# Moving small steps between the engines of a two-layer kernel: a root and a routing to GpSimd, 1-wide products to ScalarE and GpSimd, statistics per chunk, fillers in pairs

## The chip, the cores and the metric

The kernel runs on the 8 NeuronCores of one Trainium2 chip, two cores to each of four sequences. Every core works alone, with five engines: TensorE (PE in the rows, PEld its weight loads), VectorE (DVE), ScalarE (ACT), GpSimd (POOL) and the DMA queue engine (SP). The metric is the device time of the slowest core, in microseconds (us).

## What is computed

Two layers on x of 4 x 1024 x 128, in float32. Cut to what matters here:

```python
x = L0_attn_x
xn = layernorm(x)
x = x + timemix(xn) + moe0(xn)          # a recurrence over tokens with a 64x64 state per head; 8 experts, top 2
xn = layernorm(x)
x = x + window_attention(xn) + moe1(xn)  # 16 heads, window 64; one shared and 8 routed experts, top 2

# timemix: S is updated per token by decay, a rank-one correction and v k^T; then
y = wkv7(r, w, k, v, a, b)
yg = (yg - mean) / sqrt(var + eps)       # group norm per head (64 channels)
out = ((yg * gamma + beta + bonus) * g) @ oW.T

# moe1: the two largest of 8 logits
w = softmax([top1, top2]); out = sum_e gate[e] * (silu(x @ W1[e]) @ W2[e])
```

## The kernel before

**Tokens and chunks.** A core holds a window of 8 chunks of 128 tokens: four of its past (tile T = 0) and four of its own (T = 1). Past tokens serve the state alone; full outputs are made for chunk 3 (`FIRST`) and chunks 4 to 7, five "full" chunks. The second layer treats them in two parts: chunks 0 to 2 of the five (`ENDS[0] = (0, 3)`) and the last two.

**One list of steps.** `schedule()` writes out one order of steps by hand, and each engine walks the same list and does its own share of each step, strictly in order; engines meet through semaphores. So if an instruction waits, everything that stands behind it on its engine waits too. The products of the first layer's experts ("hid", "gate", "out") are independent of the recurrence and are strewn between its steps by `filler(n)`, to give TensorE work while other engines finish something. A "hid" or "gate" filler with number 3 or above (`SPLIT_FROM`) is made of two rounded parts of its weights: ScalarE rounds (`w_hi`, L968), GpSimd subtracts (`w_lo`, L839), `AHEAD` products before the product itself.

**The levels.** Within a chunk the recurrence is a triangular matrix A of 128x128 per head and per kind (slots 0 to 3 of `A[:, u]`), built by halving: level L in 1, 2, 4, ..., 64 writes the blocks that join two neighbours of L tokens, and level 0 is the diagonal. A step `("lev", L, pair)` is the products on TensorE into two banks of PSUM (one for each head, 16 matmuls for a pair of chunks); `("grow", L, T)` multiplies the decays of L tokens into `ra` (GpSimd, L864 to L867) and `bk` (VectorE, L1334) before the next level's products; `("keep", L, pair)` moves the wanted elements from the bank into A. For L from 1 to 16, `early_level` does this on VectorE with one COPY_PREDICATED of 128x512 (L1236) for each of the two banks; from 32 (16 in chunk 3) ScalarE copies whole blocks (L953). In level 0, ScalarE copies the whole bank (L1028) and GpSimd cuts all that is above the diagonal with one `affine_select` (L845).

**Own tile.** For T = 1 there are four banks in a level: those of `one` = (c40, c41), which hold chunks 4 and 5, and of `two` = (c60, c61), chunks 6 and 7. The order of this stretch (84 to 139 us) is: filler, level 0 of both pairs, then level by level: `lev one`, `lev two`, `grow`, the V half of one step of the inverse of tile 0 (`inv`), `keep one`, one or two fillers, the D half of the inverse, `keep two`. After that come `turn 1` (transposes, L1690), `tok 1` and the chain over the chunks.

**Banks.** PSUM has eight banks; `psum_plan` gives them out in turn, in the order of the list, and a product waits until its bank's last user is taken. In the kernel before, lev2 of `two` is in banks 3 and 4, which lev1 of c40 and c41 held before. Since the plan follows the list, another order of steps is another use of the banks.

**End of layer 0.** Step X, U, S, Y of a chunk are its short products; `gn` takes the statistics of the three chunks of part 0 on VectorE after Y5 (L1447, L1451), ScalarE takes the root, VectorE the reciprocal (L1458), and GpSimd four operations over all three chunks (L675 mean, L683 scale, L687 gate, L689 addition). The transposes `zT` (L1834) wait for the last of them.

**Layer 1.** The experts' h1, hid1, y1 and sum1 run for part 0 and part 1; the attention (sc, pt, av, ctx) is strewn in between. In every second step GpSimd splits a stretch of weights (`f1`, L899 and L901). `ln1 1` takes the layer norm's variance of the last two chunks on VectorE, `ln1_root 1` the square root on ScalarE (L1085), `ln1_norm 1` the reciprocal (L1163) and the scaling (L1166) on VectorE. `logit1` finds the two largest logits on VectorE; `route1` is one Exp on ScalarE (L986) and nine instructions on VectorE (L1192 to L1208), which end in the weights of the experts. `hid1` is L1506, `sum1` L1525; `pt` copies the transposed probabilities (L1498).

## Time and profile before

| | us |
|---|---|
| median of 3 runs | 309.64 (308.61 to 310.40) |
| the profiled execution's own time | 310.59 |
| its span on the slowest core (core 0) | 308.4 |
| spans of the eight cores | 304.0 to 308.4 |
| TensorE / VectorE / ScalarE / GpSimd busy on core 0 | 278.5 / 182.8 / 136.5 / 128.4 |
| mean granted TensorE clock, cores 0 to 3 / 4 to 7 | 0.969 / 0.974 |

The profiled execution took 0.95 us more than the median of the three runs, and 2.2 us more than its own span. TensorE does nearly all there is to do in time (90%); its idle time, some 30 us, and the stretches in which its granted clock is below 1.00 are what a change of order can win or lose. "1.00" is the level of 2.4 GHz; a mean of 0.5 over a stretch is 1.2 GHz throughout.

### The profile page before, as it was taken

To read this page: it belongs to the slowest core of one execution; us is meant where nothing else is said; L and a number is where in the kernel's file an instruction comes from. 1 tells how busy PE (TensorE), PEld (TensorE's weight loads), DVE (VectorE), ACT (ScalarE), POOL (GpSimd) and SP (SyncE) were. 2 spreads that over 40 slices of the span, in tenths; PEclk is the share of its full clock that TensorE was granted. 3 is DMA by queue.
4 is the path that set the end of the run, shared out by engine and by line. 5 is a ranking of instruction groups with operands and counts; after the bars stand their busy time and mean duration, and the time that the engine had idled before them with its cause. 6 is when DMAs were issued, how large, how long until landed. Compare 5 with 4: busy or idle time off the path is not lost. (4 is left out here: it accounts for less than half of the span.)

```text
span 308.4 us, 7541 instructions; the slowest of 8 cores (304.0 to 308.4 us)
## 1 busy us (share of the span) xinstructions
PE 278.5 (90%) x2836; PEld 228.9 (74%) x2836; DVE 182.8 (59%) x441; ACT 136.5 (44%) x325; POOL 128.4 (42%) x202
## 2 busy tenths in 40 slices
PE   6899899999988688979999997989959979999995
PEld 5434474558866577869888887868858969899994
DVE  4463676677657967623443363755954574667563
ACT  2434826358683211185224131464837442646340
POOL 7339747653747333416830005632312242423320
PEclk9999989999999979989999999899979999999999
DMA  6920000000000000000000005650000000000000
GB/s 157 327 100 0 3 1 0 3 0 3 2 0 2 0 2 3 3 2 3 2 2 2 0 3 192 231 191 2 2 0 4 0 0 2 19 2 3 0 2 17
DMA packets 3074, 9.95 MB, mean 32 GB/s; under 512 B 224, under 2 KB 1760, under 8 KB 2784
## 3 DMA queue, kind: packets, MB, share of 16 engines
q1 hardware_dynamic: 3040, 9.48, 9.4%
q8 instruction: 23, 0.38, 0.5%
q14 instruction: 11, 0.09, 0.1%
HBM read 9.22 MB, written 0.26 MB: 31 GB/s over the span
## 5 line engine op out<-in xcount | busy, mean ns | idle before, releaser
L1556 PE MATMUL bank<-experts,hid 128*128 128x128 f32 (+1 forms) x416 | 53.2, 294 | 6.6 <-DVE hid L1506 3.3
L1556 PEld LDWEIGHTS bank<-experts,hid 128*128 128x128 f32 (+1 forms) x416 | 48.8, 202 | 9.6 <-issue 8.2
L1556 PE MATMUL bank<-x_parts,F_parts 128*128 128x256 f32 (+1 forms) x270 | 52.3, 327 | 0.7 <-POOL F_parts L839 0.7
L1556 PEld LDWEIGHTS bank<-x_parts,F_parts 128*128 128x128 f32 x270 | 37.2, 190 | 6.9 <-issue 4.1
L1138 ACT ACTIVATE act<-bank 128x512 f32<-128x512 f32 x36 | 21.6, 613 | 24.3 <-PE bank L1556 23.9
L1556 PE MATMUL bank<-ra,bk 64*128 64x128 f32 (+1 forms) x292 | 23.0, 296 | 7.1 <-DVE A_layer L1236 4.5
L1556 PEld LDWEIGHTS bank<-ra,bk 64*128 64x128 f32 x292 | 19.9, 200 | 8.8 <-issue 7.4
L1506 DVE SCALAR_TENSOR_TENSOR hid<-act,bank 128x512 f32<-128x512 f32 x36 | 24.3, 680 | 1.9 <-ACT act L1138 1.7
L1124 ACT ACTIVATE bk<-bank,neg_max 128x128 f32<-128x128 f32 x64 | 17.4, 383 | 13.8 <-DVE neg_max L1488 13.8
L899 POOL CAST F_parts<-mix_chain 128x512 fp32r<-128x512 f32 x12 | 7.3, 611 | 37.9 <-issue 35.5
L939 ACT ACTIVATE xd_inv<-bank 128x512 f32<-128x512 f32 (+1 forms) x12 | 7.2, 597 | 33.7 <-PE bank L1556 33.7
L1236 DVE COPY_PREDICATED A_layer<-level_mask,bank 128x512 f32<-128x512 int32 (+1 forms) x28 | 21.6, 842 | 0.0
L939 ACT ACTIVATE mix_chain<-bank 128x128 f32<-128x128 f32 (+1 forms) x25 | 8.1, 341 | 24.4 <-PE bank L1556 24.4
L864 POOL TENSOR_TENSOR ra<-ra,block_decay 128x256 f32<-128x256 f32 x6 | 6.5, 1088 | 27.3 <-PE bank L1556 27.3
L1488 DVE TENSOR_REDUCE neg_max<-bank 128x4 f32<-128x512 f32 x16 | 10.3, 685 | 10.5 <-PE bank L1556 10.5
L1334 DVE TENSOR_TENSOR bk<-bk,block_decay 128x512 f32<-128x512 f32 x12 | 8.9, 741 | 12.1 <-PE bank L1556 12.1
L901 POOL TENSOR_TENSOR F_parts<-mix_chain,F_parts 128x512 fp32r<-128x512 f32 x12 | 15.3, 1278 | 1.0
L899 POOL CAST F_parts<-xd_inv 128x512 fp32r<-128x512 f32 x6 | 3.7, 612 | 27.7 <-issue 27.7
L1525 DVE SCALAR_TENSOR_TENSOR A_layer<-bank,A_layer 128x128 f32<-128x128 f32 x32 | 9.7, 343 | 9.1 <-PE bank L1556 9.1
L1556 PE MATMUL bank<-xd_inv,A_layer 64*64 64x64 f32 x352 | 14.1, 224 | 0.8 <-DVE A_layer L1236 0.5
L1556 PEld LDWEIGHTS bank<-xd_inv,mix_chain 64*64 64x64 f32 x352 | 12.1, 134 | 3.5 <-ACT xd_inv L939 2.4
L1556 PE MATMUL bank<-xd_inv,mix_chain 64*64 64x64 f32 x352 | 13.8, 221 | 0.6 <-ACT xd_inv L939 0.6
(234 smaller groups left out, 584.9 us busy)
## 6 DMA issues: line engine op xcount, KB each, us to landing
experts<-in_W SPq DMA_DIRECT2D x3, 768.0 KB, 13.2
experts<-in_F SPq DMA_DIRECT2D x1, 2304.0 KB, 10.3
mix_chain<-in_F SPq DMA_DIRECT2D x1, 1024.0 KB, 7.6
pack_proj<-in_pack_proj SPq DMA_DIRECT2D x1, 804.0 KB, 9.4
xd_inv<-in_F SPq DMA_DIRECT2D x1, 768.0 KB, 6.8
x_tile<-in_x SPq DMA_DIRECT2D x2, 256.0 KB, 3.7
mix_chain<-in_F SPq DMA_DIRECT2D x1, 512.0 KB, 5.5
pack_mix<-in_pack_mix SPq DMA_DIRECT2D x1, 485.0 KB, 7.2
```

The lines of the kernel that those rows point to most:

```text
L864: pool.tensor_tensor(v, v, dv[:, :, 0:1].broadcast_to([P, G, L]), ALU.mult).then_inc(*makes(f"grown{T}"))
L899: pool.tensor_copy(hi, F1_of(n, n + 1)).then_inc(*makes("F1_rounded"))
L901: pool.tensor_tensor(lo, F1_of(n, n + 1), hi, ALU.subtract).then_inc(*makes("F1_split"))
L939: act.activation(dst, src, ACT.Copy).then_inc(*takes(name))
L1124: ins = act.activation(prob[:, n % 2, i, cols(u)], bank(f"sc{n}_{i}")[:, cols(u)], ACT.Exp, bias=neg_max[:, n % 2, i, u:u + 1])
L1138: act.activation(act0[:, i % 3, :], bank(f"h1_{i}")[:], ACT.Tanh, scale=0.5).then_inc(*makes("tanh_done"))
L1236: ins = dve.copy_predicated(dst, mask, src)
L1334: dve.tensor_tensor(v, v, dv[:, :, 1:2].unsqueeze(1).broadcast_to([P, 2, G, L]), ALU.mult).then_inc(*makes(f"grown{T}"))
L1488: dve.tensor_reduce(neg_max[:, n % 2, i, :], bank(f"sc{n}_{i}")[:].rearrange("p (u s) -> p u s", u=QUAD), AX.X, ALU.max, negate=True).then ...
L1506: dve.scalar_tensor_tensor(out=hid1[:, e % 4, 2 * (j % 2):2 * (j % 2) + 2, :].rearrange("p k t -> p (k t)"), in0=act0[:, i % 3, :], scalar ...
L1525: ins = dve.scalar_tensor_tensor(out=acc1[:, b, :], in0=bank(f"y1_{e}")[:, cols(b - b0)], scalar=comb[1][:, b, n - 1:n], in1=acc1[:, b, :] ...
L1556: return pe.matmul(dst, lhsT, rhs, start=start, stop=stop, skip_group_check=onto)
```

## The change

Six edits. Line numbers of the kernel before are those of the rows.

1. **Fillers.** `AHEAD` 3 in place of 2, and a "hid" filler (from number 3 on) always takes its "gate" with it; the next call gives one less.
2. **1-wide products (levels 0 and 1 of the own tile).** Level 1 comes first: ScalarE copies the whole bank into the 512 odd columns (8 slots of 64), and GpSimd's `affine_select` zeroes all but the wanted element in each column. Level 0 comes second, and VectorE writes the diagonal alone with COPY_PREDICATED. The order of the products of both levels, and with it the banks, changes too. Tile 0 keeps the old way.
3. **Group norm of part 0.** The statistics of the first two chunks are taken before Y5; the third chunk's scaling, gate and addition go to VectorE (`gn_own`), so that GpSimd's four operations are two chunks wide.
4. **Root of the last two chunks' layer norm** on GpSimd (`pow` to -0.5 and one Newton step, five operations of 128x2), no square root on ScalarE and no reciprocal on VectorE.
5. **route1** on GpSimd: ScalarE gives tanh of half the gap in place of Exp; VectorE keeps the two comparisons (now in `logit1`), GpSimd does two, two and one operations.
6. One more constant (`minus_half`) among GpSimd's attention constants.

```diff
-AHEAD = 2
+AHEAD = 3
...
+    owed = 0
     def filler(n):
-        taken = []
-        while n:
+        nonlocal owed
+        taken, owed, n = [], max(owed - n, 0), max(n - owed, 0)
+        while n > 0:
             taken.append(fill.pop(0))
             n -= taken[-1][0] not in ("w_hi", "w_lo")
+            if n == 0 and taken[-1][0] == "hid" and taken[-1][1] >= SPLIT_FROM:
+                owed, n = 1, 1
         return taken
...
-    for L, n in zip([0] + LEVELS, [LEVELS[1], None, *LEVELS[2:], None]):
-        s += [("lev", L, one), ("lev", L, two)]
-        if L:
-            s.append(("grow", L, 1))
+    for L, n in zip(LEVELS, [*LEVELS[1:], None]):
+        if L == LEVELS[0]:
+            s += [("lev", 1, one), ("lev", 0, one), ("keep", 1, one), ("lev", 1, two), ("lev", 0, two), ("grow", 1, 1), ("keep", 1, two)]
+        else:
+            s += [("lev", L, one), ("lev", L, two), ("grow", L, 1)]
         s += [("inv", 0, n, "V")] if n else []
-        s.append(("keep", L, one))
-        s += filler(2 if L in LEVELS[:2] else 1) if L < LEVELS[-1] else []
+        s.append(("keep", L if L > 1 else 0, one))
+        s += filler({1: 2, 2: 2, 4: 2}.get(L, 1)) if L < LEVELS[-1] else []
         s += [("inv", 0, n, "D")] if n else []
-        s.append(("keep", L, two))
+        s.append(("keep", L if L > 1 else 0, two))
...
@@ gpsimd, step @@
+                if kind == "keep" and arg[0] == 1 and arg[1][0] in TILE_GROUPS[1]:
+                    for g in arg[1]:
+                        pool.wait_ge(*is_taken(f"lev1_{g}"))
+                        v = second(A[:, units(g)].rearrange("p u s t -> p (u s) t"), 1)
+                        pool.affine_select(out=v, in_=v, compare_op=ALU.is_equal, fill=0.0, base=0,
+                                           pattern=[[0, v.shape[1]], [-2, HALF], [0, 1]], channel_multiplier=1).then_inc(*makes("diagonal_cut"))
...
+                if kind == "ln1_root" and arg[0] == 1:
+                    pool.wait_ge(*made("norm_var1", 2))
+                    pool.tensor_tensor(r, var, minus_half[:, lo:hi], ALU.pow).then_inc(*makes("root_step"))
+                    pool.wait_ge(*made("root_step", 1))
+                    pool.tensor_tensor(t, r, r, ALU.mult).then_inc(*makes("root_step"))
...
+                    pool.tensor_tensor(var, r, t, ALU.mult).then_inc(*makes("norm_rstd1"))
+                if kind == "route1":
+                    pool.wait_ge(*made("top_exp1", p + 1))
+                    for j, sign in enumerate((-1.0, 1.0)):
+                        ins = pool.tensor_scalar(top_w[:, j, b], top_exp[:, b], 0.25 * sign, 0.25, ALU.mult, ALU.add)
...
+                    for j in range(2):
+                        ins = pool.tensor_tensor(hot[:, j, b], hot[:, j, b], top_w[:, j, b].unsqueeze(2).broadcast_to([P, nb, NE]), ALU.mult)
...
+                    pool.tensor_tensor(comb[1][:, b], hot[:, 0, b], hot[:, 1, b], ALU.add).then_inc(*makes("comb_ready1"))
@@ scalar, step @@
+                if kind == "keep" and arg[0] == 1 and arg[1][0] in TILE_GROUPS[1]:
+                    for g in arg[1]:
+                        act.wait_ge(*is_filled(f"lev1_{g}"))
+                        dst = second(A[:, units(g)].rearrange("p u s t -> p (u s) t"), 1)
+                        act.activation(dst, bank(f"lev1_{g}")[:, 0:n * HALF].rearrange("p (s g t) -> p s g t", s=n, t=1), ACT.Copy).then_inc(*takes(f"lev1_{g}"))
@@ vector, step @@
+                        if arg[0] == 0 and g in TILE_GROUPS[1]:
+                            dve.wait_ge(*is_filled(f"lev0_{g}"))
+                            dve.wait_ge(*made("diagonal_cut", CUT_ORDER.index(g) + 1))
+                            dve.copy_predicated(dst, ident[:].bitcast(I32).unsqueeze(1).broadcast_to([P, n, P]),
+                                                bank(f"lev0_{g}")[:, 0:n * P].rearrange("p (s t) -> p s t", s=n)).then_inc(*takes(f"lev0_{g}"))
...
+                if kind == "gn_own":
+                    dve.wait_ge(*made("gn_scale", 1))
+                    for u in range(2 * f, 2 * f + 2):
+                        ins = dve.tensor_scalar(y[:, u, :], y[:, u, :], gn_mom[:, u, 0:1], gn_rstd[:, u:u + 1], ALU.subtract, ALU.mult)
...
+                    dve.tensor_tensor(ym, ym, g_tok[:, f, :], ALU.mult).then_inc(*makes("z_own_step"))
...
+                    dve.tensor_tensor(ym, ym, z_add[:, f, :], ALU.add).then_inc(*makes("z_own_step"))
```

In the new list of steps the banks fall so: lev1 of `one` in 5 and 6, lev0 of `one` in 7 and 0, lev1 of `two` in 1 and 2, lev0 of `two` in 3 and 4, and from level 2 to 16 each level has `one` in 1 and 2 and `two` in 3 and 4.

## Rows read from the trace of the kernel before

**Rows 1.** The page: busy time of each engine.

```profile
PE 278.5 (90%) x2836; PEld 228.9 (74%) x2836; DVE 182.8 (59%) x441; ACT 136.5 (44%) x325; POOL 128.4 (42%) x202
```

**Rows 2.** Waits of TensorE, core 0: in total, times, longest.

```profile
PE bank L1556 <- DVE A_layer L1236: 5.0, 6, 2.7
PE bank L1556 <- DVE hid L1506: 3.3, 2, 2.9
PE bank L1834 <- POOL mix_chain L689: 1.3, 1, 1.3
```

**Rows 3.** Timeline of TensorE, level stage: start, us, what, [idle before, releaser].

```profile
97.71 1.18 PE L1556 MATMUL bank<-ra,bk 64*128 64x128 f32 x16 [0.78 <-POOL ra L866]
99.48 1.18 PE L1556 MATMUL bank<-ra,bk 64*128 64x128 f32 x16 [0.59 <-DVE A_layer L1236]
...
108.74 3.29 PE L1556 MATMUL bank<-ra,bk 64*128 64x128 f32 x32 [2.65 <-DVE A_layer L1236]
```

**Rows 4.** Windows of core 0: PE, PEld, DVE, ACT, POOL busy (x instructions), PEclk.

```profile
108.70:112.50 3.80, 3.76 (x42) 3.57 (x44) 1.22 (x2) 0.00 (x0) 0.15 (x1) 0.58 0.02 4
190.00:196.00 6.00, 5.81 (x37) 5.32 (x36) 4.10 (x13) 0.99 (x4) 3.78 (x4) 0.72 0.87 341
225.70:229.20 3.50, 3.42 (x18) 3.45 (x19) 0.92 (x3) 0.28 (x1) 0.00 (x0) 0.56 0.00 0
```

**Rows 5.** Timeline of GpSimd, core 1: the mask of levels 1, 2 and 32.

```profile
3.63 0.65 POOL L755 TENSOR_SCALAR_AFFINE_SELECT level_mask<-level_mask 128x64 f32<-128x64 f32 x1
...
5.07 0.46 POOL L755 TENSOR_SCALAR_AFFINE_SELECT level_mask<-level_mask 128x64 f32<-128x64 f32 x1
...
8.44 0.24 POOL L755 TENSOR_SCALAR_AFFINE_SELECT level_mask<-level_mask 128x64 f32<-128x64 f32 x1
```

**Rows 6.** Timeline of core 0 around level 0 of the own tile.

```profile
91.89 2.06 ACT L1028 ACTIVATE A_layer<-bank 128x512 f32<-128x512 f32 x4
...
92.55 1.23 POOL L845 TENSOR_SCALAR_AFFINE_SELECT A_layer<-A_layer 128x512 f32<-128x512 f32 x2 [4.09 <-ACT A_layer L1028]
...
96.36 1.29 POOL L866 TENSOR_TENSOR ra<-ra,decay 128x256 f32<-128x256 f32 x1
```

**Rows 7.** Timeline of VectorE, two banks: level 1, then level 4.

```profile
96.88 2.46 DVE L1236 COPY_PREDICATED A_layer<-level_mask,bank 128x512 f32<-128x512 int32 x2
...
113.56 1.29 DVE L1236 COPY_PREDICATED A_layer<-level_mask,bank 128x512 f32<-128x512 int32 x2
```

**Rows 8.** GpSimd by form: group norm, three and two chunks; a four-element operation.

```profile
L687 POOL TENSOR_TENSOR mix_chain<-mix_chain,g_tok 128x384 f32<-128x384 f32 x1 | 1.0, 998 | 0.1
...
L687 POOL TENSOR_TENSOR mix_chain<-mix_chain,g_tok 128x256 f32<-128x256 f32 x1 | 0.7, 727 | 0.1
...
L780 POOL TENSOR_TENSOR group_head<-every 128x4 f32<-128x4 f32 x1 | 0.2, 204 | 0.1
```

**Rows 9.** Timeline of core 0, first routing and norm: VectorE, then TensorE.

```profile
216.77 0.16 DVE L1192 TENSOR_SCALAR top_sum<-top_exp 128x2 f32<-128x2 f32 x1
...
219.31 1.28 DVE L1498 COPY ra<-bank 128x512 f32<-128x512 f32 x2
...
223.01 2.08 DVE L1166 TENSOR_SCALAR A_layer<-x_tile,moments,rstd 128x128 f32<-128x128 f32 x2
225.01 0.67 DVE L1506 SCALAR_TENSOR_TENSOR hid<-act,bank 128x512 f32<-128x512 f32 x1
...
218.91 1.16 PE L1556 MATMUL bank<-dx_k,A_layer 32*128 32x128 f32 x16
...
225.78 3.45 PE L1556 MATMUL bank<-experts,hid 128*128 128x128 f32 x16 [2.86 <-DVE hid L1506]
```

**Rows 10.** Timeline of core 0, second routing: VectorE, then TensorE.

```profile
250.27 0.15 DVE L1192 TENSOR_SCALAR top_sum<-top_exp 128x2 f32<-128x2 f32 x1
...
251.86 1.28 DVE L1506 SCALAR_TENSOR_TENSOR hid<-act,bank 128x512 f32<-128x512 f32 x2
...
252.64 2.02 PE L1556 MATMUL bank<-experts,hid 128*128 128x128 f32 x16 [1.67 <-issue]
```

More of the change, by code:

```diff
@@ L98 @@
 HEAD_PAIRS = [[tuple(g for g in GROUPS if GROUPS[g][0][0] == c) for c in (0, FIRST)], [tuple(g for g in GROUPS if GROUPS[g][0][0] == c) for c in range(NB, NC, 2)]]
+CUT_ORDER = [g for pairs in HEAD_PAIRS for pair in pairs for g in pair if g in FULL_GROUPS]
 UNIT = {pair: u for u, pair in enumerate(pair for g in GROUPS.values() for pair in g)}
@@ L489, in build @@
         rstd = sb("rstd", [P, NC])
+        root, root_sq, minus_half = sb("root", [P, NFULL]), sb("root_sq", [P, NFULL]), sb("minus_half", [P, NFULL])
         decay = sb("decay", [P, NC * P])
@@ L852, in step @@
                         pool.wait_ge(*is_filled(f"lev{L}_{g}"))
+                        if T and L == 1:
+                            pool.wait_ge(*is_filled(f"lev0_{g}"))
                     if m:
@@ L1161, in norm_apply @@
             def norm_apply(layer, src, dst, lo, hi, turn, ready):
-                dve.wait_ge(*made(f"norm_root{layer}", turn))
-                dve.reciprocal(rstd[:, lo:hi], rstd[:, lo:hi]).then_inc(*makes(f"norm_rstd{layer}"))
+                if layer == 0 or turn == 1:
+                    dve.wait_ge(*made(f"norm_root{layer}", turn))
+                    dve.reciprocal(rstd[:, lo:hi], rstd[:, lo:hi]).then_inc(*makes(f"norm_rstd{layer}"))
                 dve.wait_ge(*made(f"norm_rstd{layer}", turn))
@@ L1230, in early_level @@
                     src = bank(name)[:, 0:n * HALF].rearrange("p (s g t) -> p s g t", s=n, t=L)
-                if L > 1:
+                if L == 2 and g in TILE_GROUPS[1]:
+                    dve.wait_ge(*is_taken(f"lev0_{g}"))
+                elif L > 1:
                     dve.wait_ge(*is_taken(f"lev{L // 2}_{g}"))
                 elif g not in PAST_GROUPS:
-                    dve.wait_ge(*made("diagonal_cut", list(FULL_GROUPS).index(g) + 1))
+                    dve.wait_ge(*made("diagonal_cut", CUT_ORDER.index(g) + 1))
                 settle(dve)
@@ L1271, in step @@
                 if kind == "route0":
[L1272 removed]
+                    route0()
                 if kind == "logit1":
[L1274 to L1276 removed]
+                    p, b = arg[0], slice(*own_chunks(arg[0]))
+                    largest(f"logit1_{p}", 1, p, b.start, b.stop)
+                    dve.wait_ge(*made("top_ready1", 3 * p + 3))
+                    for j in range(2):
+                        ins = dve.tensor_tensor(hot[:, j, b], expert_no[:].unsqueeze(1).broadcast_to([P, b.stop - b.start, NE]),
+                                                top_atf[:, b, j:j + 1].broadcast_to([P, b.stop - b.start, NE]), ALU.is_equal)
+                    ins.then_inc(*makes("hot_ready1"))
                 if kind == "miu":
@@ L1327, in step @@
                         dve.wait_ge(*is_filled(f"lev{L}_{g}"))
+                        if T and L == 1:
+                            dve.wait_ge(*is_filled(f"lev0_{g}"))
                     if L > LEVELS[0]:
@@ L1831, in step @@
                     pe.wait_ge(*made("z_ready", p + 1))
+                    if p == 0:
+                        pe.wait_ge(*made("z_own_step", 3))
                     wait_free(pe, f"zT_{p}")
```

67 lines of the change are left out of this document (50 added, 17 removed).

## The prediction

> **What bounds the kernel.** I read the page first: TensorE is busy for 278.5 us, VectorE for 182.8, ScalarE and GpSimd for less than half of the span [rows 1]. So the end is set by TensorE, and a change pays only where TensorE stands still or runs slowly. The waits of TensorE name the places [rows 2]: 5.0 us in six waits for the level copies of VectorE, 3.3 us in two waits for `hid1`, 1.3 us for GpSimd's group norm. The timeline shows the longest level wait, 2.65 us at 108.74, and two small ones at 97.71 (GpSimd's `grow`) and 99.48 [rows 3]. The windows show what comes behind such waits: the mean granted clock is 0.58 over 3.8 us after the first, 0.72 over 6 us after the group norm's, 0.56 over 3.5 us after the one for `hid1` [rows 4], so part of each stretch ran at 1.2 GHz and the rest at 2.4. A wait removed gives back itself and some of that. The sum below is made against the profiled execution's 310.59 us; the median of the runs is 0.95 lower, and what I forecast is the median plus the same difference.
>
> **Part A, the 1-wide products.** What VectorE gains is plain. It drops four COPY_PREDICATED of level 1, a pair of which takes 2.46, so 4.9 us, and takes four with whole rows of 128, for which the pair of level 4 is the nearest row, 1.29, so 2.6 [rows 7]. ScalarE's copies are as many and as wide as before (four in 2.06 [rows 6]); their target now has every other column, a form with no row here. Since such a target doubles VectorE's copy, I bound them by 2.06 and 4.1, and take 2.06.
>
> The price lies in GpSimd's `affine_select`. Before, each was 128x512 with four rows of 128 in its pattern: two take 1.23, 0.615 each [rows 6]. The new pattern is 8 x 64 x 1: as many elements, but 512 rows of one. What a row of the pattern costs is seen where the mask is built, with 64 elements every time: 64 rows of 1 take 0.65, 32 rows of 2 take 0.46, 2 rows of 32 take 0.24 [rows 5]. That is 6.6 ns a row between the ends (0.41 / 62), 5.9 between the first two and 7.3 between the last two. With 508 more rows an `affine_select` of the change takes 0.615 + 508 x 0.0066 = 3.97 us, between 3.6 and 4.3, and there are four: 15.9 us in place of 2.5. If rows cost nothing in this form (lower end), it is 0.615 each; I take 3.97, since the first mask row is the same instruction with the same inner width of one, and only the number of rows is extended, eightfold.
>
> The Trainium skill would have it otherwise. "GPSIMD Engine Reference", § 3.1 (Elementwise — side-by-side cycle accounting), counts cycles for each element alone, 1.8 at best, with 512 elements in 768 ns. The row with four wide pattern rows agrees (0.615), the mask of level 1 doesn't (0.65 for 64). By that page the four would take 3.1 us, and the whole sum would come to the first rival's.
>
> Now what is queued behind them. GpSimd walks the list: the two of `one`, then `grow`, then the two of `two`. The first began at 92.55 [rows 6]; a ScalarE copy of 0.60 that stood ahead of it falls behind it, so 91.95. Two end at 99.9. `grow`, of which the longest operation is 1.29 [rows 6] and which took 2.7 in all beside VectorE's work, I put at 2.4 with VectorE idle: 102.3. Two more: 110.25. For each, VectorE's diagonal copy waits (its wait is on the cut), and only it frees the bank; the last takes 0.65 [rows 7], 110.9. Banks 3 and 4 are those of level 0 of `two` and then of level 2 of `two`, so TensorE starts that product at 110.95, where it started at 99.48 [rows 3]: 11.5 us later. What TensorE has meanwhile (two hid, two gate, the inverse, level 2 of `one`) fits ahead of that and hides nothing of it, because it is work that stood in the same place before.
>
> From there to `turn 1` I expect about the old time. The 2.65 us wait doesn't go away: level 4 of `two` now takes banks 3 and 4, which the last copy of level 2 frees, and the copies of level 2 are still the slow ones. Level 8 and 16 of `two` now wait for both banks of the level before instead of one (0.65 more each [rows 7]), the paired fillers cover some of it, and VectorE arrives with a little less behind it. The long idle time leaves a slow stretch as in [rows 4]. I put +0.5, between -1.5 and +2.5. Part A: +12.0.
>
> **Part B, root and first routing.** VectorE's nine routing instructions begin at 216.77 and end where `pt` begins, 219.31, though the work is tiny; the norm's scaling takes 2.08 for two, beside GpSimd's `f1`; only then comes `hid1` at 225.01, and TensorE waits 2.86 for it [rows 9]. Without them: `pt` from 216.9 to 218.2 and `hid1` 0.7 to 218.9, then the row maxima. These need TensorE's products, which end at 220.07 (218.91 + 1.16 [rows 9]): 1.3 us for them and 0.6 for `sum1` gives 221.95. The scaling is done before the next `f1` starts, so near 0.5: 222.5; `hid1` ends at 223.15 and TensorE starts at 223.2, not 225.78. It keeps 0.3 of the wait (2.55 saved), and 3.45 should become 1.95 at the full clock (1.5 saved): -4.05. ScalarE's two table loads go too, hidden here: it waited for VectorE after them.
>
> GpSimd pays: routing of five operations at 0.2 [rows 8] and their waits, 1.4 us, ahead of an `f1` that has ten us of slack; then the root, five more, 1.4 us, done at about 221.1, with 0.85 to spare. No row shows `pow`; at its cheapest it is the 0.2 of [rows 8], at its dearest I take a whole 128x256 product's 1.29 [rows 6], which would cost 0.2 us. If the root were later by more than 2.6 us, the gain of the wait would be gone.
>
> **Part C, second routing.** From 250.27 to 251.86 VectorE routes; then `hid1`, and TensorE waits 1.67 [rows 10]. The two comparisons moved ahead cost 0.25, so 1.25 of 1.6 comes back: -1.25, and down to -0.4 if GpSimd's operations delay VectorE's.
>
> **Part D, group norm.** GpSimd's three operations on the path fall from three chunks to two, 1.0 to 0.73 for one of them [rows 8], 0.7 in all. VectorE's four for the third chunk run beside them (1.0 us, and it is idle there until the sum at 191.5). The early statistics gain nothing: the reciprocal stands behind four accumulations that wait for TensorE. The wait of 1.3 [rows 2] becomes 0.6, and the output product runs nearer to full clock: -0.95, from -0.4 to -1.8.
>
> **Part E, fillers early on.** The same products in all. One wait of 0.65 for a tanh is covered by a gate product: -0.3, from 0 to -0.65. `minus_half` falls into GpSimd's idle time: 0.
>
> **Sum:** 12.0 - 4.05 - 1.25 - 0.95 - 0.3 = +5.45; 310.59 + 5.45 = 316.0 in a profiled execution, 309.64 + 5.45 = 315.1 as a median.
>
> **Rivals.** (1) Faster: the selects cost what they did, 0.615 each. Then level 2 of `two` starts at about 99.6, Part A is +0.5, and the time is 309.64 - 6.05 = 303.6. For it: the elements are as many as before. Against it: three mask rows in a straight line. It decides at 2.1 us for one select: four then cost 6.05 more in sequence, which is what the other parts save. Chance 0.12. (2) The selects are dear and the other parts fail as well: the root on GpSimd comes late (a slow `pow`), `hid1` waits as before, and Part B gives nothing: 319.2. For it: no row of `pow`, and VectorE's two scalings took 2.08 beside GpSimd's work [rows 9], so small operations can grow when both engines run. Chance 0.10. (3) Half the row cost, since the outer eight might be cheaper than the mask shows, 2.0 us each: +5.5 - 6.05, so 309.1, no change. Chance 0.05. The forecast itself: 0.73, by itself 312 to 318.
>
> **How the numbers follow.** A difference of 0.5%, 1.5 us, is about what can be told from none here. Bounds: the row cost moves the forecast by 1.4 either way, the rest of the levels by 2, the gains by 2 less or 1.5 more; the range goes to rival (2) and a little below the forecast's own: 310.0 to 319.6. It leaves out rival (1) and most of (3). Faster 0.13, same 0.07, slower 0.80.
>
> **What would show it.** Right: in the changed profile four `affine_select` of about 4 us on 128x512, TensorE idle for 7 to 8 us ahead of level 2 of `two`, `turn 1` some 12 us later than before; the wait for `hid1` near 226 (now near 238) below 0.5, no table load between the tanhs there. Wrong: selects near 0.6, and level 2 on time. If they are at 4 us and the kernel is still not slower, my claim that nothing covers them is the fault.

## The result, and the profile after

| | before | after |
|---|---|---|
| median, us | 309.7 (4 runs, 308.61 to 310.40) | 315.39 (4 runs, 315.09 to 315.81) |
| the profiled execution's own time | 310.59 | 315.09 |
| spans of the eight cores | 304.0 to 308.4 | 309.7 to 313.4 |
| mean granted clock of a core, median of cores 0 to 3 / 4 to 7 | 0.969 / 0.974 | 0.967 / 0.964 |

The ratio is 1.0188, with a 95% interval from 1.0155 to 1.0220: slower by 1.9%. The forecast was 315.1 us, from 310.0 to 319.6, and slower with a chance of 0.80. Three executions of the study (one each of e5, e6 and e12) ran some per cent longer with a lower granted clock on the cores of one die, and the medians and ratios below leave them out.

Where the time went is seen if each execution is cut at the same steps of TensorE. I took these from the timelines of all eight cores; each entry is the median over the cores. The kernels of the study stand in it too (all but e10), since the experiments are read by it. "Start" runs to the transposes `turn 0`, "levels" from there to `turn 1`, "chunks" to the transposes `zT 0`, "attention 1" to the second full set of transposes `pt`, "routing 1" to the third, "routing 2" to the transposes `cT 0`, "rest" to the end of TensorE's last instruction.

```
                              start  levels  chunks  attention 1  routing 1  routing 2  rest
before                         81.4    55.2    50.0         25.7       14.0       32.5  44.0
after (all six edits)          80.4    68.6    49.6         25.5        9.7       31.2  43.8
e1  after, products undone     81.4    57.4    49.6         25.5        9.7       31.2  43.8
e2  after, wide select         81.4    56.5    50.4         25.8        9.7       31.2  43.8
e3  before + products          81.9    69.8    49.8         26.8       13.5       33.1  43.9
e4  before + root, routing     81.9    55.4    50.0         26.1        9.7       31.2  43.8
e5  before + root              80.5    55.1    50.0         25.6       11.1       32.5  43.8
e6  before + group norm        80.6    55.2    49.6         25.7       14.0       33.2  43.9
e7  before + fillers           81.3    57.4    49.8         25.6       13.3       33.1  43.9
e8  before + edits 3 to 6      80.2    55.2    49.6         25.6        9.7       31.2  43.8
e9  e2 without the fillers     82.1    59.4    49.6         25.5        9.7       31.2  43.8
e11 before + AHEAD = 3         81.1    55.0    49.9         26.1       14.0       32.5  43.9
e12 e8 + one step moved        82.2    52.8    49.6         25.6        9.8       31.2  43.8
```

The first column scatters from 79 to 84 us over the cores, whatever the kernel. It says nothing of an edit. The others mostly repeat within 1.5 us over the cores (the levels within 2.2 in the changed kernel, and in e3 they run from 69.3 to 73.9). So the change lost 13.4 us in the levels and won 4.3 and 1.3 in the two routings and 0.4 in the chunks.

A stage grows when TensorE stands still for longer, or when the same products take longer at a lower granted clock. The windows of TensorE over the levels (median of the cores: idle us, busy us, granted clock) tell the two apart:

```
                              idle   busy   clock
before                         8.7   46.6    0.94
after (all six edits)         20.0   48.6    0.85
e1  after, products undone    12.3   45.1    0.94
e2  after, wide select        10.9   45.6    0.94
e3  before + products         20.0   49.6    0.85
e7  before + fillers          12.3   45.1    0.94
e8  before + edits 3 to 6      8.7   46.6    0.94
e9  e2 without the fillers    10.8   48.6    0.91
e12 e8 + one step moved        7.5   45.4    0.97
```

Of the 13.4 us lost, 11.3 are idle time and 2.0 slower products.

GpSimd's timeline of the levels, on the slowest core (core 3), is the loss itself (start, us, what, count, [idle before and its releaser]):

```profile
88.74 8.12 POOL L859 TENSOR_SCALAR_AFFINE_SELECT A_layer<-A_layer 128x512 f32<-128x512 f32 x2 [3.44 <-ACT A_layer L1084]
96.83 0.84 POOL L886 TENSOR_TENSOR ra<-ra,decay 128x256 f32<-128x256 f32 x1
...
98.44 0.61 POOL L889 TENSOR_TENSOR block_decay<-decay 128x256 f32<-128x256 f32 x1
99.00 8.11 POOL L859 TENSOR_SCALAR_AFFINE_SELECT A_layer<-A_layer 128x512 f32<-128x512 f32 x2
```

Behind it stand VectorE's diagonal copies and TensorE's products:

```profile
103.21 0.73 DVE L1398 COPY_PREDICATED A_layer<-ident,bank 128x512 f32<-128x512 int32 x1 [2.47 <-POOL A_layer L859]
107.24 0.73 DVE L1398 COPY_PREDICATED A_layer<-ident,bank 128x512 f32<-128x512 int32 x1 [3.31 <-POOL A_layer L859]
```

```profile
94.15 1.62 PE L1654 MATMUL bank<-x_parts,F_parts 128*128 128x512 f32 x3 [2.20 <-issue]
97.88 1.97 PE L1654 MATMUL bank<-xd_inv,mix_chain 64*64 64x64 f32 x32 [2.11 <-DVE A_layer L1398]
...
108.12 2.08 PE L1654 MATMUL bank<-ra,bk 64*128 64x128 f32 x16 [6.64 <-DVE A_layer L1398]
...
118.09 2.08 PE L1654 MATMUL bank<-ra,bk 64*128 64x128 f32 x16 [2.46 <-DVE A_layer L1302]
```

A select takes 4.06 us. Two of them hold back the first diagonal copy; `grow` and two more hold back the last. Level 2 of `two` therefore starts at 108.12, which is 27.1 us after `turn 0` (81.0) on this core. In the kernel before the same product stood 15.3 us after it [rows 3]. The wait of 2.65 us is still there, now 2.46 at level 4. The products behind each wait are slow as well: 16 of them take 2.08, where they took 1.18 [rows 3]. The window over them shows why (columns as in [rows 4]):

```profile
108.00:112.00 4.00, 3.88 (x51) 3.62 (x52) 1.49 (x3) 0.22 (x1) 1.48 (x2) 0.60 0.00 0
```

The granted clock is 0.60, so most of this stretch ran at 1.2 GHz, after TensorE had been idle for 6.64 us. On the other seven cores that wait is 6.24 to 6.26 us and the 16 products take the same 2.08.

The first routing is where the change won. GpSimd with the routing and the root, then VectorE, then TensorE, core 3:

```profile
226.65 0.34 POOL L945 TENSOR_SCALAR top_w<-top_exp 128x2 f32<-128x2 f32 x2 [2.46 <-ACT top_exp L1041]
...
229.63 0.73 POOL L929 TENSOR_TENSOR root<-rstd,minus_half 128x2 f32<-128x2 f32 x1
...
231.27 0.20 POOL L937 TENSOR_TENSOR rstd<-root,root_sq 128x2 f32<-128x2 f32 x1
```

```profile
232.27 0.60 DVE L1230 TENSOR_SCALAR A_layer<-x_tile,moments,rstd 128x128 f32<-128x128 f32 x2
232.78 0.68 DVE L1604 SCALAR_TENSOR_TENSOR hid<-act,bank 128x512 f32<-128x512 f32 x1
```

```profile
233.56 2.02 PE L1654 MATMUL bank<-experts,hid 128*128 128x128 f32 x16 [0.20 <-issue]
...
253.88 2.02 PE L1654 MATMUL bank<-experts,hid 128*128 128x128 f32 x16 [0.47 <-DVE hid L1604]
```

The waits of 2.86 and 1.67 us for `hid1` [rows 9, 10] are 0.20 and 0.47, and the 16 products that took 3.45 take 2.02. ScalarE's timeline has no table load left between 225 and 236.

### The profile page after: what moved, and what is told of

Same layout as the page of the kernel before. It is cut to its first block and busy times, and to the rows that moved or that the text cites. A ratio compares the mean times of both kernels' runs of the same rounds, so it can differ in the third digit from the quotient of the medians.

```text
span 313.4 us, 7546 instructions; the slowest of 8 cores (309.7 to 313.4 us)
## 1 busy us (share of the span) xinstructions
PE 275.5 (88%) x2836; PEld 228.0 (73%) x2836; DVE 178.0 (57%) x432; ACT 134.0 (43%) x322; POOL 143.2 (46%) x218
## 5 line engine op out<-in xcount | busy, mean ns | idle before, releaser
L1654 PE MATMUL bank<-x_parts,F_parts 128*128 128x256 f32 (+1 forms) x270 | 50.5, 323 | 2.2 <-issue 2.2
L1654 PE MATMUL bank<-experts,hid 128*128 128x128 f32 (+1 forms) x416 | 49.8, 281 | 2.4 <-DVE hid L1483 0.8
L1654 PEld LDWEIGHTS bank<-experts,hid 128*128 128x128 f32 (+1 forms) x416 | 45.6, 191 | 5.3 <-issue 3.8
L1654 PE MATMUL bank<-ra,bk 64*128 64x128 f32 (+1 forms) x292 | 25.2, 315 | 12.1 <-DVE A_layer L1398 6.6
L1654 PEld LDWEIGHTS bank<-ra,bk 64*128 64x128 f32 x292 | 22.0, 221 | 13.6 <-issue 13.2
L1654 PE MATMUL bank<-xd_inv,mix_chain 64*64 64x64 f32 x352 | 14.6, 229 | 4.0 <-DVE A_layer L1398 2.1
L1654 PEld LDWEIGHTS bank<-xd_inv,mix_chain 64*64 64x64 f32 x352 | 12.9, 142 | 6.7 <-issue 4.5
L859 POOL TENSOR_SCALAR_AFFINE_SELECT A_layer<-A_layer 128x512 f32<-128x512 f32 x4 | 16.2, 4078 | 3.4 <-ACT A_layer L1084 3.4
L1586 DVE TENSOR_REDUCE neg_max<-bank 128x4 f32<-128x512 f32 x16 | 10.3, 685 | 11.7 <-PE bank L1654 11.7
L1302 DVE COPY_PREDICATED A_layer<-level_mask,bank 128x512 f32<-128x512 int32 (+1 forms) x24 | 16.7, 760 | 0.0
L687 POOL TENSOR_TENSOR mix_chain<-mix_chain 128x256 f32<-128x256 f32 x2 | 1.2, 616 | 30.1 <-DVE mix_chain L1534 30.1
```

The lines of the kernel that those rows point to most:

```text
L859: pool.affine_select(out=v, in_=v, compare_op=ALU.is_equal, fill=0.0, base=0, pattern=[[0, v.shape[1]], [-2, HALF], [0, 1]], channel_multi ...
L1302: ins = dve.copy_predicated(dst, mask, src)
L1586: dve.tensor_reduce(neg_max[:, n % 2, i, :], bank(f"sc{n}_{i}")[:].rearrange("p (u s) -> p u s", u=QUAD), AX.X, ALU.max, negate=True).then ...
L1654: return pe.matmul(dst, lhsT, rhs, start=start, stop=stop, skip_group_check=onto)
```

## The experiments

**Which part lost, and does it lose by itself?** e1 takes the products (edit 2) out of the changed kernel. e3 puts them alone into the kernel before.

> The changed kernel with edit 2 undone: levels 0 and 1 of the own tile by ScalarE, GpSimd's wide select and VectorE as in the kernel before; routing, root, group norm and fillers as changed. If the products' four selects are the one loss and the other edits keep what they gave: 315.4 less 12.5 to 14 gives 301.4 to 302.9, ratio to before 0.973 to 0.978, with 'turn 1' some 55 us after 'turn 0'. Rival: the other edits' gains hang on the idle time that the selects made (later stages meet readier engines, fillers come later): then 304 to 307.

Measured: 304.71 us, ratio 0.9814 (0.9767 to 0.9860).

```diff
-        if L == LEVELS[0]:
-            s += [("lev", 1, one), ("lev", 0, one), ("keep", 1, one), ("lev", 1, two), ("lev", 0, two), ("grow", 1, 1), ("keep", 1, two)]
...
+        s += [("lev", L, one), ("lev", L, two)]
...
```

> The kernel before with edit 2 alone (products of levels 0 and 1 by ScalarE, GpSimd's narrow select and VectorE; fillers in the old places by number). By the theory the edit costs here what it costs in the changed kernel: 309.7 plus 12 to 14 gives 321.7 to 323.7, ratio 1.039 to 1.045. Rival, it interacts with the fillers in pairs (the 0.65 us wait for the split) or with the later stages: under 320 or above 325.

Measured: 326.0 us, ratio 1.0487 (1.0427 to 1.0548). So the products are the loss in both directions, but it isn't one number: 10.7 us between the changed kernel and e1, 15 to 16 between e3 and the kernel before. Both of my figures missed, each by some 2 us upwards, and both times lie in the ranges of the rivals (304 to 307, above 325). For e1 the rival's reason doesn't hold, as both routings keep their gains (9.7 and 31.2 us). The table says where the time went: e1 needs 57.4 us for the levels, not the 55.2 of before, and e3 69.8, not 68.6. Up to the end of the levels, what e1 has and the kernel before lacks, and what e3 lacks and the changed kernel has, is edit 1, the fillers. In e3 attention 1 and routing 2 are longer too, by 1.1 and 0.6 us; that is unexplained.

**What in the products lost?** e2 alters one thing in the changed kernel, the form of the select. It masks the same elements.

```diff
-                        v = second(A[:, units(g)].rearrange("p u s t -> p (u s) t"), 1)
+                        v = second(A[:, units(g)].rearrange("p u s t -> p (u s) t"), 1)[:, :, :, 0]
...
-                                           pattern=[[0, v.shape[1]], [-2, HALF], [0, 1]], channel_multiplier=1)
+                                           pattern=[[0, v.shape[1]], [-2, HALF]], channel_multiplier=1)
```

> The changed kernel with one thing altered: the same four selects over the same elements are written with 64-wide rows (8 of them) instead of 512 rows of one element. If the price is per row of the pattern (6.6 ns each and 0.58 at the base): 0.62 to 0.7 us a select instead of 4.08, TensorE's 6.6 us wait goes, and the time is near 303 (302 to 304.5). Rival, the price is per element or comes from writing every second column: the selects stay near 4.1 us (or half of it, if the stride is the half of it: 2 us, 309), and the time at 315. A second rival: the new order of the steps with its banks costs by itself, then the selects fall and the time stays above 306.

Measured: 305.17 us, ratio 0.9819 (0.9759 to 0.9878). The selects and level 2 of `two`, core 3:

```profile
89.29 1.29 POOL L859 TENSOR_SCALAR_AFFINE_SELECT A_layer<-A_layer 128x512 f32<-128x512 f32 x2 [3.44 <-ACT A_layer L1084]
```

```profile
97.06 1.18 PE L1654 MATMUL bank<-ra,bk 64*128 64x128 f32 x16 [1.11 <-DVE A_layer L1398]
...
106.14 1.35 PE L1654 MATMUL bank<-ra,bk 64*128 64x128 f32 x16 [2.62 <-DVE A_layer L1302]
```

The same elements now take two thirds of a microsecond a select, the wait of 6.64 is 1.11, and the levels take 56.5 us instead of 68.6. With the trailing dimension of one dropped, the whole change is faster than the kernel before. The total stands 2 us above what I expected, and the levels 1.3 us above the kernel before: that is left for the fillers and the new order.

**The price by itself.** e10 is the kernel with edits 3 to 6. It also runs selects of nine forms over 512 elements, one after the other, on GpSimd near the end. They are extra work that nothing uses, so its total says nothing.

```diff
+                    for v, n, r in ((flat, 4, 128), (flat, 8, 64), (even, 8, 64), (flat, 32, 16), (flat, 64, 8), (flat, 128, 4), (flat, 256, 2), (flat, 512, 1), (even, 512, 1)):
...
+                        pool.affine_select(out=v, in_=v, compare_op=ALU.is_equal, fill=0.0, base=0, pattern=pat, channel_multiplier=1)
```

> The kernel with edits 3 to 6 and, behind the last split of weights, nine selects on GpSimd over 512 elements per partition that differ in the rows of their pattern (4, 8, 8 on every other element, 32, 64, 128, 256, 512, 512 on every other element), two products by a mask (flat, every other element) and pow over 2, 16 and 128 elements; their results are used by nothing. Price per row (theory): 0.58 us plus 6.6 to 6.75 ns a row, so 0.62, 0.68, 0.68, 0.8, 1.0, 1.45, 2.3, 4.05, 4.05; the stride costs nothing. Rival, the price is a matter of the innermost width being one: all but the last two near 0.7. The product by a mask: 1.2 to 1.3 us in either form, so the dearest alternative is a third of the narrow select. pow: if it costs per element, 128 elements take above 3 us where 2 took 0.73; if by the instruction, 0.8.

Measured on core 0, windows with one select each (length, then busy time of PE, PEld, DVE, ACT, POOL, clock): 4, 8, 8 strided, 32, 64, 128, 256, 512 and 512 strided rows, in this order (a count of 2 or 3 takes in the edge of a neighbour); the last two are the product by a mask, flat and strided.

```profile
285.50:286.25 0.75, 0.75 (x9) 0.75 (x8) 0.71 (x4) 0.00 (x0) 0.66 (x1) 1.00 0.00 0
286.25:286.97 0.72, 0.72 (x8) 0.70 (x6) 0.72 (x3) 0.71 (x2) 0.66 (x1) 1.00 0.00 0
286.97:287.72 0.75, 0.75 (x8) 0.70 (x7) 0.62 (x1) 0.70 (x2) 0.68 (x1) 1.00 0.00 0
287.72:288.62 0.90, 0.90 (x11) 0.90 (x10) 0.00 (x0) 0.07 (x1) 0.84 (x1) 1.00 0.06 18
288.62:289.80 1.18, 1.18 (x13) 1.18 (x12) 0.69 (x3) 0.00 (x0) 1.10 (x1) 1.00 0.00 0
289.80:291.45 1.65, 1.65 (x17) 1.65 (x17) 1.48 (x3) 1.08 (x2) 1.62 (x1) 1.00 0.00 0
291.45:293.95 2.50, 1.27 (x12) 1.08 (x10) 1.30 (x3) 0.12 (x1) 2.36 (x3) 1.00 0.00 0
293.95:298.10 4.15, 0.00 (x0) 0.00 (x0) 0.00 (x0) 0.00 (x0) 4.08 (x2) 0.86 0.00 0
298.10:302.22 4.12, 0.00 (x0) 0.00 (x0) 0.00 (x0) 0.00 (x0) 4.07 (x1) 0.50 0.00 0
302.22:303.60 1.38, 0.00 (x0) 0.00 (x0) 0.00 (x0) 0.00 (x0) 1.27 (x2) 0.50 0.00 0
303.60:304.93 1.33, 0.00 (x0) 0.00 (x0) 0.00 (x0) 0.00 (x0) 1.28 (x1) 0.50 0.00 0
```

From 256 to 512 rows it is 1.72 us, 6.7 ns a row; from 8 to 512 it is 3.42, 6.8 ns a row. The 128 rows lie 0.15 us above that line. A stride of two costs nothing. The rival, that only the width of one is dear, is out: width two costs 2.36. The Trainium skill, "GPSIMD Engine Reference", § 3.1 (Elementwise — side-by-side cycle accounting), counts by the element, with 768 ns for 512 of them at best. By that rule all nine forms would cost alike; the trace is near it up to 32 rows (0.66 to 0.84 us), and at 512 rows it is 4.08 us. The measurement decides.

The same run shows `pow`, over 128, 16 and 2 elements (GpSimd by line and form; busy time, mean ns):

```profile
L963 POOL TENSOR_TENSOR decay<-decay,minus_half 128x128 f32<-128x128 f32 x1 | 20.7, 20727 | 0.1
...
L963 POOL TENSOR_TENSOR decay<-decay,minus_half 128x16 f32<-128x16 f32 x1 | 2.9, 2894 | 0.1
...
L963 POOL TENSOR_TENSOR decay<-decay,minus_half 128x2 f32<-128x2 f32 x1 | 0.7, 726 | 0.1
```

That is 155 to 159 ns an element from one form to the next. The root is cheap on GpSimd only since it has two elements.

**The gains.** e4 is the kernel before with edits 4 to 6 (the rest of the diff left out), e5 with the root alone (edit 4).

```diff
-                    act.activation(top_exp[:, b0:b1], top_gap[:, b0:b1], ACT.Exp).then_inc(*makes("top_exp" + L))
...
+                        act.activation(top_exp[:, b0:b1], top_gap[:, b0:b1], ACT.Tanh, scale=0.5).then_inc(*makes("top_exp" + L))
...
+                if kind == "ln1_root" and arg[0] == 1:
...
+                if kind == "route1":
```

> The kernel before with edits 4 to 6 alone (the second layer norm's root by pow on GpSimd, both routings of layer 1 on GpSimd, Tanh instead of Exp). Predicted parts B and C: 4.05 and 1.25, so 304.4. From the stages of the changed profile: 4.2 and up to 1.9, so 303.6. Rival, a good part of the gain in these stages comes from fillers, clock or from what stands before: 306 to 307.5.

Measured: 304.3 us, ratio 0.9807 (0.9767 to 0.9847). Routing 1 falls from 14.0 to 9.7 us and routing 2 from 32.5 to 31.2, the same as in the changed kernel. Parts B and C need nothing of the other edits.

```diff
+                if kind == "ln1_root" and arg[0] == 1:
...
+                    pool.wait_ge(*made("norm_var1", 2))
+                    pool.tensor_tensor(r, var, minus_half[:, lo:hi], ALU.pow).then_inc(*makes("root_step"))
```

> The kernel before with edit 4 alone (the root by pow on GpSimd; both routings stay on VectorE with Exp). It splits part B. My theory: the nine routing instructions ahead of the copies (216.77 to 219.31) are what makes hid1 late, and the root only frees VectorE's reciprocal and ScalarE's table; then little comes back, 0.8 us (0 to 1.5), 309 in all, and the stretch from the second to the third set of transposes pt stays above 12.5 us (14.0 before, 9.7 with both). Rival: the scalings at 223.01 (2.08 us), late because of the root's chain, are the cause, and the root alone gives 3 us or more (stretch of 11 or less, 306.5). The second routing keeps its wait of 1.7 us either way.

Measured: 307.26 us, ratio 0.9919 (0.9892 to 0.9946); routing 1 takes 11.1, routing 2 the old 32.5. My theory falls and the rival stands, near its figures: the root alone gives 2.9 of the 4.3 us. VectorE, GpSimd and TensorE of core 0:

```profile
218.56 0.92 DVE L1183 TENSOR_SCALAR A_layer<-x_tile,moments,rstd 128x128 f32<-128x128 f32 x2
219.41 0.68 DVE L1523 SCALAR_TENSOR_TENSOR hid<-act,bank 128x512 f32<-128x512 f32 x1
```

```profile
218.79 0.61 POOL L901 CAST F_parts<-mix_chain 128x512 fp32r<-128x512 f32 x1 [2.16 <-issue]
```

```profile
220.18 2.02 PE L1573 MATMUL bank<-experts,hid 128*128 128x128 f32 x16 [1.52 <-DVE hid L1523]
```

```profile
220.00:223.50 3.50, 2.90 (x24) 2.69 (x24) 1.77 (x6) 1.73 (x4) 0.75 (x1) 1.00 0.00 0
```

The last row is the window behind that wait, with a granted clock of 1.00 (0.56 before [rows 4]). The nine routing instructions are still ahead of `hid1`. But the two scalings take 0.92 instead of 2.08 [rows 9], the wait 1.52 instead of 2.86, and the 16 products behind it 2.02 instead of 3.45. The wait of 1.52 us was followed by products at the full clock on seven cores (on core 1 the 16 took 3.08), the one of 2.86 on none (3.45 to 3.76). So half of the root's gain (3.45 - 2.02 = 1.43 of 2.9) is clock. The routing gives the last 1.3 us of wait and no clock.

**The group norm.** e6 is the kernel before with edit 3 alone. The lines below are shortened at both ends.

```diff
-("S", NB + 1), *filler(len(fill)), ("Y", NB + 1), ("gn", 0),
+("S", NB + 1), ("gn_stats", 0), *filler(len(fill)), ("Y", NB + 1), ("gn", 0),
...
-("S", NB + 2), ("Y", NB + 2),
+("S", NB + 2), ("gn_own", 0), ("Y", NB + 2),
```

> The kernel before with edit 3 alone (group norm: statistics per chunk, third chunk on VectorE). Predicted part D: -0.95 (308.8). From the changed profile, where VectorE's own steps end at 200.0 and GpSimd's at 199.5, I now expect a wait of 1.1 us instead of 1.3 and -0.2 to -0.4, no difference that can be told (309.4). Rival: in the changed kernel the f1 transfers or the clock hid it, and alone it gives its 1 us: 308.7 with a wait of 0.6.

Measured: 310.0 us, ratio 1.0005 (0.9989 to 1.0020): no difference. The chunks take 49.6 us instead of 50.0, and TensorE still waits 1.1 us for `zT`. The timelines of the changed kernel show what ends that wait (VectorE, GpSimd, TensorE):

```profile
197.72 1.06 DVE L1549 TENSOR_SCALAR mix_chain<-mix_chain 128x64 f32<-128x64 f32 x2
198.88 0.79 DVE L1554 TENSOR_TENSOR mix_chain<-mix_chain,g_tok 128x128 f32<-128x128 f32 x1
199.71 0.29 DVE L1556 TENSOR_TENSOR mix_chain<-mix_chain 128x128 f32<-128x128 f32 x1
```

```profile
198.00 0.72 POOL L699 TENSOR_TENSOR mix_chain<-mix_chain,g_tok 128x256 f32<-128x256 f32 x1
198.81 0.72 POOL L701 TENSOR_TENSOR mix_chain<-mix_chain 128x256 f32<-128x256 f32 x1
```

```profile
200.11 0.87 PE L1934 MATMUL bank<-ident,mix_chain 128*128 128x128 f32 x3 [1.11 <-POOL mix_chain L701]
```

GpSimd's last operation ends at 199.53, VectorE's at 200.00, and TensorE starts at 200.11. The profile puts the wait down to GpSimd, but GpSimd was done half a microsecond earlier: it is VectorE's own share. That share takes 2.28 us: beside GpSimd two scalings of 128x64 need 1.06 (two of 128x128 take 0.60 with GpSimd idle) and the product of 128x128 needs 0.79, while the addition of the same size needs 0.29 once GpSimd is done. The Trainium skill, "SBUF — State Buffer", SBUF: two separate sides, states that the two engines share one pair of ports as an exclusive lock, and that an operation of VectorE with two inputs in SBUF waits for the whole of a GpSimd operation that reads SBUF and began first. The trace fits that: the product was issued 0.07 us behind L701 and ended 0.14 after it. That it is this lock was not tried by itself.

**The fillers.** e7 is the kernel before with edit 1 alone, e11 with its first half, the splits three products ahead.

```diff
-AHEAD = 2
+AHEAD = 3
...
+            if n == 0 and taken[-1][0] == "hid" and taken[-1][1] >= SPLIT_FROM:
+                owed, n = 1, 1
```

> The kernel before with edit 1 alone (fillers in pairs, parts three products ahead). Predicted part E: -0.3 (309.4). Now, since the run with the old products took 57.4 us from turn 0 to turn 1 where the kernel before takes 55.3, I expect that the pairs cost 2 us there with the old order of the levels (one long wait of 3.2 instead of 2.65 and short ones besides) and give up to 0.8 ahead of turn 0: 311 (310 to 312), ratio 1.002 to 1.008. Rival: the 2 us come from the other edits (GpSimd's memset, later clock), then this kernel takes 309.4 with 55.3 us in that stretch.

Measured: 311.44 us, ratio 1.0041 (1.0020 to 1.0063), levels 57.4 us.

```diff
-AHEAD = 2
+AHEAD = 3
```

> The kernel before with AHEAD = 3 alone: the parts of the weights are made three products ahead instead of two, and the products stay where they were. It splits edit 1, which cost 2.2 us from turn 0 to turn 1. My theory: the pairing costs (two products together, then a gap where VectorE's copies are waited for), so here that stretch stays at 55.3 (54.9 to 55.7), the wait of 0.65 for a split ahead of turn 0 goes, and the time is 309.5, the same as before. Rival: the earlier splits stand ahead of GpSimd's grow and ScalarE's copies and delay the levels; then 57 us here, and 311.5.

Measured: 310.37 us, ratio 1.0000 (0.9988 to 1.0012), levels 55.0. So earlier splits cost nothing and give nothing, and it is the pairing that costs 2.2 us in the levels: 3.6 us more of idle time, less 1.5 in the products. TensorE in e7, core 4:

```profile
90.56 1.15 PE L1561 MATMUL bank<-xd_inv,mix_chain 64*64 64x64 f32 x32 [0.70 <-ACT xd_inv L944]
...
108.87 3.59 PE L1561 MATMUL bank<-ra,bk 64*128 64x128 f32 x32 [3.23 <-DVE A_layer L1241]
...
114.28 1.15 PE L1561 MATMUL bank<-xd_inv,mix_chain 64*64 64x64 f32 x32 [0.70 <-ACT xd_inv L944]
```

Where a pair has been given out, the next place gets none, and the D half of the inverse stands right behind the V half. TensorE then waits 0.70 us for ScalarE's copy of V, three times (the third at 126.02), which a filler had covered before. The longest wait has grown from 2.65 to 3.23 us.

e8 is the kernel before with edits 3 to 6 (the diffs of e4 and e6 together). e9 is e2, the changed kernel with the wide select, less the diff of e7: `AHEAD` is 2 again and no product is owed, while the counts by level stay.

> The kernel before with edits 3 to 6 (group norm, root, routing) and with neither the products nor the fillers of the change. If the fillers cost 2 us in the old order and the group norm gives 0.3: 304.3 less 0.3 gives 304.0 at most, 303 to 304.3, the fastest so far. Rival: the fillers cost nothing and then it is at the 304.7 of the run with the old products.

Measured: 302.73 us, ratio 0.9775 (0.9750 to 0.9800), 0.3 us below what I expected.

> The change with the wide select (64-wide rows) and without its fillers (old counts, two products ahead). With fillers the stretch from turn 0 to turn 1 took 56.5 us with the wide select and 57.4 with the old products. If the fillers cost 2.2 us in either order: 54.4 here (0.9 less than the kernel before), and the time is 302.0 (301.3 to 302.8), at or a little below the 302.7 of edits 3 to 6 alone. Rival: the fillers cost only with the old order (with the narrow select they gave 1.2 us: 68.6 with, 69.8 without), then 57 to 58 here and 304 to 305.

Measured: 308.6 us, ratio 0.9949 (0.9934 to 0.9964), levels 59.4 us. My theory fell. The rival had the direction right, but its figures (57 to 58 and 304 to 305) were too small. With the new order of the products the pairs win 2.9 us (56.5 against 59.4), with the old order they lose 2.2. They don't win it by idle time: TensorE stands still for 10.9 us with the pairs and 10.8 without. The same products take 45.6 us with them and 48.6 without, at granted clocks of 0.94 and 0.91. The longest wait in e9 is for the first filler's consumer on VectorE, `hid`, which stands behind the level copies of `one`, and the products behind it are slow (core 4, TensorE, then VectorE):

```profile
103.14 3.19 PE L1649 MATMUL bank<-experts,hid 128*128 128x128 f32 x16 [2.64 <-DVE hid L1478]
```

```profile
100.06 2.41 DVE L1297 COPY_PREDICATED A_layer<-level_mask,bank 128x512 f32<-128x512 int32 x2
102.28 0.71 DVE L1478 TENSOR_TENSOR hid<-act,bank 128x512 f32<-128x512 f32 x1
```

**A better version.** The longest wait of the levels, 2.65 us [rows 3], is in every kernel with the old order and unpaired fillers. e12 is e8 with the filler `out 2 0` moved from ahead of `keep two` to behind it, at level 2.

```diff
-        s += filler(2 if L in LEVELS[:2] else 1) if L < LEVELS[-1] else []
+        f = filler(2 if L in LEVELS[:2] else 1) if L < LEVELS[-1] else []
+        behind = [x for x in f if x[0] == "out"] if L == LEVELS[1] else []
+        s += [x for x in f if x not in behind]
         s += [("inv", 0, n, "D")] if n else []
         s.append(("keep", L, two))
+        s += behind
```

> The kernel with edits 3 to 6, and one step moved: at level 2 of the own tile the filler 'out 2 0' (1.77 us on TensorE, four accumulations of 1.31 in all on VectorE) goes from ahead of 'keep two' to behind it. TensorE's longest wait in the levels (2.65 us ahead of level 4, in every kernel with the old order) is for VectorE's copies of 'keep two', which stand behind these accumulations. If VectorE's queue sets it: the wait falls by 1.15 to 1.3 us, to about 1.4, the stretch from turn 0 to turn 1 goes from 55.2 to 54.0 and the time from 302.7 to 301.5. Rival: the slow copies themselves (2.42 us a pair) and the inverse's copy ahead of them set it, or the accumulations then stand in the way of grow: then 55 us in that stretch or more, and 302.7 to 304.

Measured: 301.3 us, ratio 0.9718 (0.9674 to 0.9762), the fastest of all; levels 52.8 us. Core 4, TensorE, then VectorE:

```profile
104.36 2.27 PE L1620 MATMUL bank<-ra,bk 64*128 64x128 f32 x32 [0.76 <-DVE A_layer L1279]
106.55 1.15 PE L1620 MATMUL bank<-xd_inv,A_layer 64*64 64x64 f32 x32
```

```profile
102.94 2.42 DVE L1279 COPY_PREDICATED A_layer<-level_mask,bank 128x512 f32<-128x512 int32 x2
105.17 1.31 DVE L1468 SCALAR_TENSOR_TENSOR x_tile<-bank,comb,x_tile 128x128 f32<-128x128 f32 x4
```

The accumulations (1.31 us) now fall behind the copies and the wait is 0.76; with two small new waits ahead of it (0.44 and 0.15) TensorE stands still for 1.3 us less. I had expected a wait of 1.4 and levels of 54.0: the idle time fell by what I said, the gain by the clock was not in my figures. The 32 products behind the wait take 2.27 where they took 3.29 [rows 3]. The windows over the products that follow it, in e12 and then in e8, have the clock:

```profile
104.30:108.10 3.80, 3.75 (x66) 3.44 (x67) 3.22 (x7) 0.35 (x1) 1.15 (x1) 1.00 0.02 4
```

```profile
104.50:108.30 3.80, 3.73 (x44) 3.44 (x46) 1.34 (x2) 0.00 (x0) 0.24 (x1) 0.66 0.00 0
```

Gained in the levels are 2.4 us, 1.3 by the idle time and 1.1 by the clock. Against e8 the interval of the total does not separate the two; the levels do (52.0 to 53.0 on all cores, against 54.5 to 55.5).

The length of a wait does not by itself say what comes behind it. In the kernel before, every core ends the levels with the same two waits, 0.98 and then 0.89 us, and the same 16 products. Core 3 and core 5:

```profile
134.64 2.08 PE L1556 MATMUL bank<-ra,bk 64*128 64x128 f32 x16 [0.89 <-ACT A_layer L953]
```

```profile
132.11 1.16 PE L1556 MATMUL bank<-ra,bk 64*128 64x128 f32 x16 [0.89 <-ACT A_layer L953]
```

## Why the prediction was right, and where not

The verdict and the size held: +5.45 forecast, +5.7 measured. By its steps:

- **Part A, the row cost: right.** 3.97 us a select predicted, 4.06 measured, 6.7 to 6.8 ns a row against 6.6 from the mask. e2 shows that the rows are the cause and e10 gives the line. The queue behind it came as worked out: level 2 of `two` 11.8 us later on core 3 against core 0 before (11.5 predicted), with `grow` at 2.2 us (2.4 predicted). The ScalarE copies stayed near the lower bound (four in 2.29, against 2.06). I looked for one wait of 7 to 8 us and found 6.64 (6.24 to 6.26 on the other cores), with two more of 2.1 to 2.2 ahead of it.
- **Part A, "from there to `turn 1` I expect about the old time", +0.5: too small.** The levels lost 13.4 us in all, so it was 1.6. The long idle time did leave slow stretches, as I said, and they cost 2.0 us in all. e2, which has no narrow select, still needs 1.3 us more than the kernel before: it is the new order and the fillers.
- **Part B: the sum right (4.05 predicted, 4.3 measured), the reason half.** I worked the wait out as if the nine routing instructions were the main thing in it. e5 shows that the root alone gives 2.9 us, by the shorter scalings and by the clock, which a wait of 1.5 us did not lower. The root was ready 0.8 us before it was needed, as predicted (0.85), with `pow` at 0.73.
- **Part C: right,** 1.25 predicted, 1.3 measured.
- **Part D: mis-sized.** -0.95 predicted; -0.4 in the chunks, and alone no difference. The step that failed is "VectorE's four for the third chunk run beside them (1.0 us)": they took 2.28 and set the end in GpSimd's place.
- **Part E: wrong step, -0.3.** I counted only the wait of 0.65 that a pair covers, and not those that open where the pair is missing. In the kernel before, the pairing costs 2.2 us in the levels. In the new order of the levels it wins (1.2 with the narrow select, 2.9 with the wide one), so that in this change it helped by 0.9 us more than I said, while part A without it is +14.6 (e3), 2.6 more than I said. Together I had +11.7 for the levels, and they came out at +13.4.
- **The total is closer than its steps, and that is luck.** By the stages behind the first the change costs 7.0 us, not 5.45: the levels are 1.7 worse and part D 0.55, parts B and C 0.3 better, and the rest 0.4 better. The measured +5.7 is smaller mainly because the first stretch came out 1.0 us shorter in the profiled execution, and that stretch scatters whatever the kernel.
- **The rivals.** e2 is rival (1) made real: its 305.2 us stands against 303.6, 1.6 us off, of which 1.3 lie in the levels (order and fillers). Rival (2) didn't come, since two elements of `pow` are cheap; rival (3) fell with 6.8 ns a row.

Open is how the 1.3 us of e2 divides between the new order, the banks and the fillers, since no run separated the banks from the order. Open too is why the granted clock is higher with the pairs in the new order.

## What to carry to other kernels

Before work goes to another engine, find the row of the trace that is nearest in shape, the count of rows in its access pattern included; a trailing dimension of one in a pattern can cost more than the whole change brings. Two edits that touch the same queue have no prices of their own: the pairing of the fillers was worth +2.2 or -2.9 us by what stood around it, so each belongs in both neighbourhoods. Where slow products follow a wait of TensorE, shortening it can bring more than its length: 1.3 us less of it gave 2.9 us in e5 and 2.4 in e12. So try the longest one first, even if only by moving what stands in front of its releaser. And count idle time and slow products apart: e9 and e2 stand still for equally long and are 2.9 us apart.

## What the runs showed of the hardware

- GpSimd's `affine_select`: 0.66 us for 512 elements in 4 or 8 rows, 4.08 in 512 rows, on adjacent elements and on every other one alike.
- GpSimd's `pow`: 0.73, 2.89 and 20.7 us for 2, 16 and 128 elements.
- VectorE's two scalings of 128x128: 0.60 us with GpSimd idle, 0.92 where GpSimd began a cast 0.2 us after them, 2.08 where GpSimd's cast and subtraction stood beside them from 223.05 to 225.00.
- TensorE: behind a wait of 1.52 us 16 products of the experts took 2.02 on seven cores and 3.08 on one, behind 2.86 us 3.45 to 3.76. Behind 0.76 us 32 of a level took 2.26 or 2.27 on every core, behind 2.65 (e8) 3.17 to 3.69. Behind 6.24 to 6.64 a level's 16 took 2.08 on every core instead of 1.18.
- The wait alone does not settle it: behind 2.62 us in e2 a level's 16 took from 1.16 to 2.08 by the core, and behind 0.89 us in the kernel before the last level's 16 took from 1.16 to 2.08 as well.
